# Holding the input back until the value weights are in, and running the value matmuls two tiles behind

### What does this kernel compute?

```python
# x: (8, 2048, 1024); one batch row per core
h = layernorm(x)                                    # no gain, no offset
qkv = h @ W_w.T + W_b                               # 1024 -> 3072
q, k, v = split(qkv)                                # 16 heads of 64
attn = q @ k.T / 32 + causal mask + bias[key - query]
o = softmax(attn) @ v
y = h + o @ proj_w.T + proj_b                       # then layernorm with gain and offset
x = x + layernorm(layernorm_gb(y))
...
# feed-forward: activations rounded to 8 bits, ternary weights (scale from mean |w|)
gate, up = silu(aq(h2) @ wq(w_gate).T), aq(h2) @ wq(w_up).T
x = x + layernorm(aq(gate * up) @ wq(w_down).T)
```

### Which lines change?

On the sync queue the third tile of x, and so all that stands behind it, is issued only when the eight transfers of the value weights have landed. On GpSimd's queue the value weights come right after the identity, the q and k weights of the first pair behind them; the reversal matrix and the bias table are issued after the statistics of tile 9, the q and k weights of the second pair after those of tile 11. TensorE computes values two tiles behind the transposes instead of four, and VectorE keeps them three behind instead of five. The scaling of the q bias on VectorE moves from tile 2 to tile 3.

```diff
@@ sync_program
             for t in range(4):
+                if t == 2:
+
+                    E.wait_ge(l_wv, 16 * 8)
                 E.dma_start(out=x_sb[:, t, :], in_=x_in[t * 128:(t + 1) * 128, :]).then_inc(l_x[t], 16)
             E.dma_start(out=wb_sb[:], in_=wb_pc).then_inc(l_const, 16)
             E.dma_start(out=mask_sb[:], in_=mask_in).then_inc(l_const, 16)
@@ gpsimd_program
             E.dma_start(out=id_bf[:], in_=id_in).then_inc(l_id, 16)
-            load_qk(0)
             for kc in range(8):
                 E.dma_start(out=wv_bf[:, kc, :], in_=wvT[kc * 128:(kc + 1) * 128, :]).then_inc(l_wv, 16)
-            E.dma_start(out=j_bf[:], in_=j_in).then_inc(l_j, 16)
-            E.dma_start(out=rpb_dram, in_=rpbmt).then_inc(l_rpb, 16)
-            load_qk(1)
+            load_qk(0)
@@ (in the loop over tiles t)
                 E.tensor_tensor(nbx[:, t:t + 1], nbx[:, t:t + 1], rsx[:, t:t + 1], OP.mult).then_inc(p_rsx, 1)
+                if t == 9:
+                    E.dma_start(out=j_bf[:], in_=j_in).then_inc(l_j, 16)
+                    E.dma_start(out=rpb_dram, in_=rpbmt).then_inc(l_rpb, 16)
+                if t == 11:
+                    load_qk(1)
@@ tensor_program
-                if t >= 4:
-                    values(t - 4)
+                if t >= 2:
+                    values(t - 2)
             small(6)
             small(7)
-            for t in range(NT - 4, NT):
+            for t in range(NT - 2, NT):
                 values(t)
@@ vector_program
                 norm_x(t)
-                if t == 2:
+                if t == 3:
                     E.wait_ge(l_const, 32)
                     E.tensor_scalar(wbq_sb[:], wb_sb[:, 0:8], 1.0 / 32.0, None, OP.mult).then_inc(v_set, 1)
-                if t >= 5:
-                    keep_values(t - 5)
-            for t in range(NT - 5, NT):
+                if t >= 3:
+                    keep_values(t - 3)
+            for t in range(NT - 3, NT):
                 keep_values(t)
```

### What did one profiled run look like?

The page is one execution under the profiler, slowest core; times in us unless marked ns, Lnnn a source line. Parts: engine busy times, 40 slices in busy tenths (PEclk is TensorE's granted clock), DMA queues, the critical chain, the costliest instruction groups (busy, mean ns, idle before and its releaser), DMA issues.

```text
span 1293.4 us, 24087 instructions; the slowest of 8 cores (1284.5 to 1293.4 us)
## 1 busy us (share of the span) xinstructions
PE 1228.7 (95%) x8070; PEld 499.1 (39%) x8070; DVE 799.4 (62%) x1124; ACT 603.4 (47%) x775; POOL 241.8 (19%) x386
## 2 busy tenths in 40 slices
PE   1999999999999999999999999999999999999995
PEld 0443333333333332244444444444444444444442
DVE  3555657699676874765567566656655665675532
ACT  1462878878888877743312332332233233323311
POOL 4330110111111021211202212220221122022101
PEclk9998999999999999999999999999999999999997
DMA  9999999977889887333564666646455555746455
GB/s 203 286 287 199 315 296 336 294 257 203 236 239 253 248 273 236 122 102 71 134 174 131 141 166 149 137 122 189 130 142 151 155 131 128 194 124 150 122 148 146
DMA packets 202968, 243.15 MB, mean 188 GB/s; under 512 B 92496, under 2 KB 166352, under 8 KB 202848
## 3 DMA queue, kind: packets, MB, share of 16 engines
q1 hardware_dynamic: 196272, 222.41, 59.9%
q0 software_dynamic: 5520, 14.99, 6.7%
q10 hardware_dynamic: 1056, 4.19, 0.8%
HBM read 212.38 MB, written 16.91 MB: 177 GB/s over the span
## 4 chain that ended last, share of the span: by engine, by line
PE 88%; DMA 5%; DVE 3%; ACT 2%; issue 2%; POOL 0%; DVEq 0%; SPq 0%; ACTq 0%; POOLq 0%
PE ps_g L701 16%; PE ps_u L704 16%; PE ps_dn L720 16%; PE ps_sm L601 9%; PE ps_s L634 8%; PE ps_o L657 7%; PE ps_den L660 4%; PE ps_s L639 4%; DMA x_sb<-x 4%; PE ps_pj L669 4%; PE ps_v L585 2%; PE ps_last L720 1%; ACT gu_i L1133 1%; DMA wd_sb<-wd_q 1%; ACT p_sb L1079 0%
## 5 line engine op out<-in xcount | busy, mean ns | idle before, releaser
L1079 ACT ACTIVATE p_sb<-ps_s 128x1024 bf16<-128x1024 f32 (+1 forms) x320 | 280.1, 901 | 52.4 <-PE ps_s L639 42.1
L701 PE MATMUL ps_g<-wg_sb,xq_fm 128*128 128x512 fp8e4 x1024 | 241.9, 379 | 2.8 <-DVE gu L907 2.2
L704 PE MATMUL ps_u<-wu_sb,xq_fm 128*128 128x512 fp8e4 x1024 | 241.9, 379 | 0.0
L720 PE MATMUL ps_dn<-wd_sb,gq_fm 128*128 128x512 fp8e4 x960 | 221.9, 379 | 1.9 <-ACT ob L1144 1.9
L1127 ACT ACTIVATE g_act<-ps_g,rsg 128x512 bf16<-128x512 f32 x128 | 86.8, 682 | 290.2 <-PE ps_u L704 288.9
L907 DVE TENSOR_TENSOR gu<-g_act,ps_u 128x512 f32<-128x512 bf16 x128 | 87.4, 683 | 212.7 <-ACT g_act L1127 212.7
L701 PEld LDWEIGHTS ps_g<-wg_sb,xq_fm 128*128 128x128 bf16 x1024 | 99.8, 98 | 124.4 <-issue 5.1
L704 PEld LDWEIGHTS ps_u<-wu_sb,xq_fm 128*128 128x128 bf16 x1024 | 100.2, 98 | 120.8
L720 PEld LDWEIGHTS ps_dn<-wd_sb,gq_fm 128*128 128x128 bf16 x960 | 93.7, 98 | 115.7 <-issue 3.1
L634 PE MATMUL ps_s<-oT,k_sb 64*64 64x512 bf16 (+3 forms) x1280 | 121.7, 368 | 5.2 <-ACT p_sb L1079 2.1
L601 PE MATMUL ps_sm<-xn_fm,wqk_bf 128*128 128x512 bf16 x512 | 125.9, 392 | 0.0
(11 more groups left out here) (123 smaller groups left out, 1210.4 us busy)
## 6 DMA issues: line engine op xcount, KB each, us to landing
wd_sb<-wd_q SPq DMA_DIRECT2D x128, 512.0 KB, 4.4
chunk<-wuT SPq DMA_DIRECT2D x44, 512.0 KB, 6.1
chunk<-wdT SPq DMA_DIRECT2D x40, 512.0 KB, 5.4
chunk<-wgT SPq DMA_DIRECT2D x32, 512.0 KB, 8.5
chunk_more<-wdT SPq DMA_DIRECT2D x24, 512.0 KB, 21.6
chunk_more<-wuT SPq DMA_DIRECT2D x20, 512.0 KB, 19.4
x_sb<-x SPq DMA_DIRECT2D x16, 512.0 KB, 13.3
chunk_q<-wgT SPq DMA_DIRECT2D x16, 512.0 KB, 14.7
```

The lines of the kernel that those rows point to most:

```text
L701: E.matmul(ps_g[k % 2][:], xq_fm[:, t % 2, kc, :], wg_sb[:, kc, k * 512:(k + 1) * 512], start=(kc == 0), stop=(kc == 7))
L704: mm = E.matmul(ps_u[k % 2][:], xq_fm[:, t % 2, kc, :], wu_sb[:, kc, k * 512:(k + 1) * 512], start=(kc == 0), stop=(kc == 7))
L720: mm = E.matmul(to[:, fh * 512:(fh + 1) * 512], gq_fm[:, kc, :], wd_sb[:, pi % 4, kc - 4 * i, fh * 512:(fh + 1) * 512], start=(kc == 0), s ...
L1079: E.activation(p_sb[:, gg % 3, :, 0:n], ps_s[gg % 2][:, :, 0:n], AF.Exp, scale=1.0).then_inc(a_exp, 1)
```

### How fast was the old version?

| what | before |
|---|---|
| median of 3 runs | 1300.46 us (1297.32 to 1301.27) |
| time of the profiled execution | 1295.05 us |
| its span, slowest core (all 8 cores) | 1293.4 us (1284.5 to 1293.4) |
| TensorE matmul busy | 1228.7 us (95%) |
| VectorE / ScalarE / GpSimd busy | 799.4 / 603.4 / 241.8 us |
| chain that ended last: TensorE / DMA | 88% / 5% |
| chain, line of x loads (`x_sb<-x`) | 4% |
| first scores matmul | 118.12 us |

### What happened to the run time?

Run time went up by 0.68%.

The change makes the kernel slower. Over 20 runs the median is 1310.32 us (1299.34 to 1362.28), that of the kernel before 1297.47 us (1293.65 to 1387.22, 20 runs); the ratio is 1.0068, 95% interval 1.0045 to 1.0092, which is 8.8 us of 1297.47. In some runs of either kernel the cores of a die show a lower granted clock and take several per cent longer; such runs are in the medians and are left out of every ratio and every count of cores.

What follows compares the result with a forecast made beforehand. The first stage was taken as bound by transfers until 33.7 us, then by TensorE; ending near 112 us instead of 118.1, with TensorE-bound attention keeping the 6 us gain, it gave 1294 us, range 1288 to 1301 us.

Steps and rivals of the forecast that it cites:

- The value weights land near 20 us, first values start near 31 us: First stage: two tiles of x and the value weights need 3.7 + 14.2 = 18 us by queue rates; values follow.
- Behind them lie the same 79 us of TensorE, with 1 to 2 us of waits; the stage ends near 112 us: First stage after values start: 79.3 us busy, 0.6 us transpose, waits down from 5.1 us; end near 112, not 118.1.
- Nothing is removed; bytes are put in another order: Loads of the first 118 us: only their order changes, so that value matmuls can start sooner; no size of its own.
- Attention after it is bound by TensorE and keeps the gain: Attention behind the first stage: bound by TensorE, so the first stage's gain of 6 us is kept.
- The case on the other side: First stage: weights land near 36 us, values start near 46, stage ends near 126; 1308 us; slower by over 0.3%: 0.10.

### Why was the prediction wrong?

Main cause, shown by runs: running the values only two tiles behind the transposes. With that one part put into the old kernel alone the time rose by 0.87%; with it alone undone the changed kernel was within noise of the old one (ratio 1.0012). With the hold on x taken out and all else kept, the loss stayed (ratio 1.0076). The loss passes through the stream of feed-forward weights that VectorE sums and quantizes beside attention: with 2.75 MB of weight blocks left out the changed kernel gave back 10.4 us and the old one 2.7. The traces show how it starts. VectorE takes in values before it normalizes the next tile and waits there for TensorE (3.01 us on the slowest core); only the normalization frees a buffer of x, so the sync queue asks for nothing from 38.4 to 43.7 us, the DMA engines stand idle for 6.6 us in the first 112 us instead of 4.0, and by 260 us they have moved 70.2 MB instead of 72.8 (means over the cores). VectorE's last sum of a weight block starts at 262.9 instead of 254.2 us, and on a part of the cores VectorE is still quantizing when the feed-forward part should start.

- "The value weights land near 20 us, first values start near 31 us": nearly right. They landed at 22.6 us and values started at 33.9 us on the slowest core, against 39.6 us on the slowest core before. That sum, built from the share and the bytes of each queue, held. The Trainium skill ("DMA: Bandwidth & Descriptors", section "Issuing engines are not separate DMA queues") says that transfers of all issuing engines interleave on the same 16 engines; the trace agrees, as the value weights landed in 12.3 us with x held back and in 23.3 us with it alongside.
- "Behind them lie the same 79 us of TensorE, with 1 to 2 us of waits; the stage ends near 112 us": this is the first step that failed. Four cores did start scores at 111.9 to 112.7 us, the others at 115.1 to 118.5, and the mean did not move (114.95 against 115.04 us). On the slowest core TensorE stood for 4.17 us between 79 and 118.1 us, in a chain that shows 15.72 us of one transfer of x. The prediction called the stage bound by TensorE after 33.7 us, although the DMA engines were at a share of 1.01 up to 79 us and the chain of the kernel before went through two more waits for x there, 12.68 us from 46.92 and 13.11 us from 62.14: the last tiles of x came when the bytes in front of them had moved, and idle engines put that off. This step alone leaves no gain on the metric, since the slowest core's scores started at 118.5 us, where it was 118.1.
- "Nothing is removed; bytes are put in another order": wrong for the time of the engines. Order decides who waits for whom, and here it made the requests themselves later.
- "Attention after it is bound by TensorE and keeps the gain": this is the step that turned the sign. It holds for seven of the eight cores of the changed kernel's profile: where TensorE did not wait for VectorE's first feed-forward tile, in any kernel that was run, the first gate matmul came 434.6 to 438.2 us after the first scores. But a second path, VectorE's stream of weights, ends at the same place. It needs some 30 us from VectorE's first feed-forward instruction to that matmul; before, there were 40.9 to 52.6 us, so it had some 11 to 23 us to spare. On the slowest core after, VectorE came 23 us later than on the slowest before, TensorE waited 3.43 us, and its first matmuls behind the wait took 2.4 us longer. The prediction put this path at nothing.
- The case on the other side, weights landing only near 36 us and a stage end near 126 us, was not what happened. That its time of 1308 us is near the measured 1310.3 is luck.

Open: the changed kernel with the values four tiles behind had its last sums as late (262.8 us) and yet no tail. TensorE was later in it (first scores at 120.5 us), and only one profile of each was taken, so how the two kinds of lateness share in its ratio of 1.0012 stays open, and so does why late sums cost time on more cores once the values are close behind. Which cores fall late differs from run to run, and scatter of the weight stream between 260 and 500 us takes part in it; no run isolated that. The 2.6 us of idle time are also less than the 8.7 us by which the sums are late: the other bytes are missing from time in which the engines count as busy, for a reason that was not found.

### What carries over to other kernels?

Where the DMA engines are full for hundreds of microseconds, bytes that a reordering fails to move ahead of that stretch are not made up: count the share of the engines and the bytes in each stretch, and ask for every change of order what now delays the next request. An in-order engine that both frees a load buffer and takes in results ties the loads to the results; the distance between the two is what keeps the queue full. And look for the second path and what it has to spare. Here it was some 11 to 23 us, which covered the 7.3 us by which the first feed-forward tile came later on average, but not the 23 us on one core, and the metric takes the slowest of eight. On the slowest core before, VectorE waited 2.68 us for TensorE just ahead of that tile; this wait is not what its path had to spare, which is read where the two paths meet.

### What did the runs show of the hardware?

- The value weights with their cast fill the engines at few counted bytes: on core 0 after, from 10 to 20 us, the share was 1.05 at 157 GB/s; from 60 to 80 us, with mostly plain loads, it was 1.00 at 281 GB/s, and on core 7 before 1.00 at 327. GB/s alone would have called the stretch with the casts half empty.
- The stage's end differs within neighbouring cores after the change: cores 0, 2, 4 and 6 at 115.1 to 118.5 us, cores 1, 3, 5 and 7 at 111.9 to 112.7. The Trainium skill ("HBM Reference", section "Specifications (TRN2)") says that two cores share the bandwidth of a memory domain. That one core of each pair ends its first stage sooner may be chance: with 2.75 MB of weight blocks left out later on, the same first stage ended first on core 0, 2, 5 and 6 of the pairs. The late tail does come in such pairs: of the 76 pairs 0-1, 2-3, 4-5 and 6-7 in 19 runs of the change, 15 had both cores over 1300 us and 12 had one; paired as 1-2, 3-0, 5-6 and 7-4 it is 7 and 28. That shared bandwidth is the reason is not shown.
- After a stand TensorE's first groups are slow. On core 0 after, the first 8 gate matmuls took 3.57 us instead of 1.89 after a wait of 3.43 us; the granted clock reads 0.50, the level of 1.2 GHz, from 558.0 to 563.2 us and 1.00, that of 2.4 GHz, from 565.6, while core 7 before, which did not wait, reads 1.00 from 556 to 580 us. Likewise the first 16 value matmuls took 5.88 us instead of 3.45; TensorE had stood for 18.89 us up to 30.45 us and done little but 16 short transposes since. Their weight loads follow each other 0.43 us apart until 38.6 us, and three come within 0.53 us at 38.9. The view gives 1.00 for the stretch from 28 to 45 us, but the first clock record of this core begins at 38.8 us, so for these the clock is not shown.
